# A perceiver block: a second, transposed copy of the context, 64-row slot inputs with early bias loads, and position heads side by side

**Trace summary.** The page is one execution under the profiler, slowest core; times in us unless marked ns, Lnnn a source line. Parts: engine busy times, 40 slices in busy tenths (PEclk is TensorE's granted clock), DMA queues, the critical chain, the costliest instruction groups (busy, mean ns, idle before and its releaser), DMA issues. The chain is left out here.

```text
span 561.9 us, 9046 instructions
## 1 busy us (share of the span) xinstructions
PE 492.7 (88%) x3560; PEld 342.0 (61%) x3560; DVE 285.1 (51%) x519; ACT 211.2 (38%) x403; POOL 174.8 (31%) x159
## 2 busy tenths in 40 slices
PE   7799989999987999999995698697977995699997
PEld 3377765655544778777774587565854544583454
DVE  1774025434435883343551598688657860005555
ACT  0152133423334433243430386742244651223333
POOL 0003343112002355800000544167444320006773
PEclk9969999999996999999999598988997998699999
DMA  7980001543835000155567789020000005700111
GB/s 279 333 342 0 1 0 38 220 192 150 308 141 161 9 1 0 53 163 167 162 189 225 198 199 367 17 71 1 1 1 0 0 2 143 230 1 20 38 39 56
DMA packets 21993, 63.51 MB, mean 113 GB/s; under 512 B 2368, under 2 KB 3904, under 8 KB 19776
## 3 DMA queue, kind: packets, MB, share of 16 engines
q1 hardware_dynamic: 21952, 62.95, 34.0%
HBM read 50.35 MB, written 12.58 MB: 112 GB/s over the span
## 5 line engine op out<-in xcount | busy, mean ns | idle before, releaser
L1656 POOL TENSOR_TENSOR so_lo<-so,so_hi 128x512 fp32r<-128x512 f32 x28 | 35.2, 1288 | 61.8 <-ACT so_hi L1737 61.8
L1750 DVE TENSOR_TENSOR so<-bank,M 128x512 f32<-128x512 f32 x32 | 22.1, 692 | 54.1 <-PE bank L1694 50.6
L1682 PE MATMUL bank<-SI,WR 128*128 128x256 f32 x128 | 31.0, 407 | 11.6 <-ACT Hs L1731 10.6
L1682 PEld LDWEIGHTS bank<-SI,WR 128*128 128x128 f32 x128 | 26.2, 206 | 16.8 <-ACT Hs L1731 11.0
L1023 ACT ACTIVATE qp<-bank 128x320 f32<-128x320 f32 x32 | 22.3, 805 | 29.2 <-PE bank L884 29.2
L547 PEld LDWEIGHTS bank<-ident,ctx 128*128 128x128 f32 x256 | 27.8, 141 | 8.2 <-issue 7.0
L980 DVE COPY qp<-bank 128x320 f32<-128x320 f32 x32 | 22.0, 774 | 19.7 <-PE bank L884 19.7
L547 PE MATMUL bank<-ident,ctx 128*128 128x128 f32 x256 | 30.1, 275 | 1.6 <-PEq L268 0.9
L1737 ACT ACTIVATE so_hi<-so 128x512 fp32r<-128x512 f32 x32 | 20.2, 633 | 29.7 <-PE bank L1712 18.3
L1546 PE MATMUL bank<-d_bd,XN 128*128 128x512 f32 x64 | 30.5, 621 | 1.0 <-DVE SI L1602 1.0
L606 DVE COPY ctxT<-bank 128x512 f32<-128x512 f32 x32 | 22.0, 689 | 17.5 <-PE bank L547 17.2
(11 more groups left out here) (243 smaller groups left out, 1134.4 us busy)
## 6 DMA issues: line engine op xcount, KB each, us to landing
ctx<-in_ctx SPq DMA_DIRECT2D x16, 1024.0 KB, 6.9
scr_c2p<-qp SPq DMA_DIRECT2D x8, 640.0 KB
scr_p2c<-qp SPq DMA_DIRECT2D x8, 640.0 KB
c2p<-scr_c2p SPq DMA_DIRECT2D x16, 256.0 KB, 4.0
p2c<-scr_p2c SPq DMA_DIRECT2D x32, 128.0 KB, 4.2
WR<-in_w SPq DMA_DIRECT2D x1, 4096.0 KB, 13.7
X<-in_x SPq DMA_DIRECT2D x1, 2048.0 KB, 11.3
XN<-in_w SPq DMA_DIRECT2D x1, 2048.0 KB, 18.5
```

Of the source, the lines that this page charges most:

```text
L1656: eng.tensor_tensor(so_lo[n % NSO][:, :], so[n % NSO][:, :], so_hi[n % NSO][:, :].bitcast(F32), ALU.subtract).then_inc(ready, 1)
L1682: last = pe.matmul(bank[e % 4][:, 0:B * SL], W1[:, e, c, :], SI[:, c, e, :, :], start=(c == 0), stop=(c == NC - 1))
L1750: dve.tensor_tensor(so[n % NSO][:, :], bank[g][:, :], b2x[:, g, :], ALU.add).then_inc(so_ready, 1)
```

**Starting point.**

| what | value |
|---|---|
| median of 3 runs | 560.51 us (559.08 to 564.01) |
| the profiled execution | 563.65 us, span 561.9 us |
| TensorE matmuls busy | 492.7 us, 88% |
| VectorE / ScalarE / GpSimd busy | 285.1 / 211.2 / 174.8 us |
| mean granted clock of TensorE | 0.939 |
| transfers | 63.51 MB, mean 113 GB/s |
| context stage on TensorE | from 74.86 to 172.8 us |
| routing and first expert layer on TensorE | 420.4 to 506.2 us |

**Computes.**

```python
# 1: cross attention
q = layernorm(x) @ Wq.T + bq;  k, v = split(ctx @ Wk.T + bk)
p = softmax(where(mask, -inf, q @ k.T))
x = x + (p @ v) @ Wfc.T + bfc
# 2: self attention with relative positions, 16 heads of 32
s = q @ k.T / sqrt(96) + take(q @ pos_k.T, rel) / 8 + take(k @ pos_q.T, rel).T / 8
x = x + softmax(s) @ v @ Wo + bo
# 3: soft mixture of 16 experts with 16 slots each
logits = einsum('bnd,des->bnes', unit(layernorm(x)), unit(mu))
dispatch, combine = softmax(logits, over experts), softmax(logits, over experts and slots)
slot_in = einsum('bnd,bnes->besd', xn, dispatch)
h = gelu(einsum('besd,edh->besh', slot_in, w1) + b1)
slot_out = einsum('besh,ehd->besd', h, w2) + b2
x = x + einsum('besd,bnes->bnd', slot_out, combine)
```

**Change tried.** A second copy of the context, transposed on the host before the launch, is an input; the transposes and their copies go, both copies are loaded, and scores, probabilities, attention and its transposes get two banks each and run one tile further apart. Tiles 1 and 2 of the untransposed copy are loaded from the context block on, since their buffers exist only there. Slot inputs are two products of 64 rows and 256 columns per chunk, from a dispatch matrix without zeros. Biases and the first half of w2 are loaded in the routing block, the second half after the last slot input. The position heads are interleaved by the matmul's PSUM address rather than by the copy. A bias product is summed on VectorE.

```diff
...
-                ctx = [sb01(f"ctx{u}", [P, 2, KB, D]) for u in range(3)]
+                ctxT = [sb01(f"ctxT{u}", [P, 2, NC, KEYS]) for u in range(3)]
+                ctx0 = sb01("ctx0", [P, 2, KB, D])
...
+                def load_ctxT(sp, t):
+                    for b in range(2):
+                        sp.dma_start(ctxT[t % 3][:, b, :, :], a["ctxT"][2 * t + b]).then_inc(ctxT_loaded[t % 3], 16)
+
+                def load_first(sp):
+                    load_ctxT(sp, 0)
+                    load_ctx(sp, ctx0, 0)
+                    load_ctxT(sp, 1)
+                    load_ctxT(sp, 2)
...
-    spread = sb("xattn_bias_spread", [P, 3, NC, P])
+    spread = sb("xattn_bias_spread", [P, 3, NC, 32])
+    bias_prod = sb("bias_prod", [P, NC])
+    bias_dot = sb("bias_dot", [P, 1])
...
-            for c in range(NC):
-                last = pe.matmul(bank[7][:, 0:2], spread[:, 1, c, :], spread[:, 0, c, 0:2],
-                                 start=(c == 0), stop=(c == NC - 1))
-            last.then_inc(fold_done, 1)
+            pe.wait_ge(dot_ready, 2)
+            pe.matmul(bank[7][:, 0:1], ones[:, :], bias_dot[:, :], start=True, stop=True).then_inc(fold_done, 1)
...
-                    dve.tensor_scalar(spread[:, k, c, :], ones[:, :], cols[:, k, c:c + 1], None,
+                    dve.tensor_scalar(spread[:, k, c, :], ones[:, 0:32], cols[:, k, c:c + 1], None,
                                       ALU.mult).then_inc(spread_ready, 1)
+            dve.tensor_tensor(bias_prod[:, :], cols[:, 0, :], cols[:, 1, :], ALU.mult).then_inc(dot_ready, 1)
+            dve.wait_ge(dot_ready, 1)
+            dve.tensor_reduce(bias_dot[:, :], bias_prod[:, :], AX_X, ALU.add).then_inc(dot_ready, 1)
...
+    ctx = [ctx0] + [sb(f"ctx{u}", [P, 2, KB, D]) for u in (1, 2)]
...
-    turn_banks, s_bank, p_bank, o_bank, at_bank = bank[0:4], bank[4], bank[5], bank[6], bank[7]
-
-    turned = sem("ctx_turned")
-    turned_read = [sem("ctx_turned_read_dve"), sem("ctx_turned_read_act")]
+    s_banks, p_banks, o_banks, at_banks = bank[0:2], bank[2:4], bank[4:6], bank[6:8]
...
+            for t in (1, 2):
+                load_ctx(sp, ctx[t], t)
             for t in range(3, T):
+                sp.wait_ge(scores_done, t - 2)
+                load_ctxT(sp, t)
                 sp.wait_ge(pv_done, t - 2)
-                load_ctx(sp, t)
+                load_ctx(sp, ctx[t % 3], t)
             load_projection_weights(sp)
...
-            def turn_context(t):
-                pe.wait_ge(ctx_loaded[t % 3], 32 * (t // 3 + 1))
-                for i in range(NB):
-                    b, c = i // NC, i % NC
-                    n = (NB * t + i - 4) // 2 + 1
-                    if NB * t + i >= 4:
-                        pe.wait_ge(turned_read[i % 2], n)
-                    for k in range(KB):
-                        last = pe.transpose(turn_banks[i % 4][:, k * P:(k + 1) * P],
-                                            ctx[t % 3][:, b, k, c * P:(c + 1) * P], ident[:, :])
-                    last.then_inc(turned, 1)
-
             def scores(t):
-                if t:
-                    pe.wait_ge(sm_ready, t)
-                for e in range(2):
-                    pe.wait_ge(turned_read[e], 4 * (t + 1))
+                pe.wait_ge(ctxT_loaded[t % 3], 32 * (t // 3 + 1))
+                if t >= 2:
+                    pe.wait_ge(sm_ready, t - 1)
                 for c in range(NC):
                     for b in range(2):
-                        last = pe.matmul(s_bank[64 * b:64 * b + 64, :],
+                        last = pe.matmul(s_banks[t % 2][64 * b:64 * b + 64, :],
                                          QT[:, c, t * P + 64 * b:t * P + 64 * b + 64],
-                                         ctxT[t % 2][:, b, c, :], start=(c == 0), stop=(c == NC - 1))
+                                         ctxT[t % 3][:, b, c, :], start=(c == 0), stop=(c == NC - 1))
                 last.then_inc(scores_done, 1)
 
             def turn_probs(t):
                 pe.wait_ge(prob_ready, t + 1)
-                if t:
-                    pe.wait_ge(probT_ready, t)
-                transposes(pe, p_bank, prob[t % 2], KB).then_inc(prob_turned, 1)
+                if t >= 2:
+                    pe.wait_ge(probT_ready, t - 1)
+                transposes(pe, p_banks[t % 2], sm[t % 2], KB).then_inc(prob_turned, 1)
 
             def attend(t):
+                pe.wait_ge(ctx_loaded[t % 3], 32 * (t // 3 + 1))
                 pe.wait_ge(probT_ready, t + 1)
-                if t:
-                    pe.wait_ge(att_ready, t)
+                if t >= 2:
+                    pe.wait_ge(att_ready, t - 1)
                 for k in range(KB):
                     for b in range(2):
-                        last = pe.matmul(o_bank[64 * b:64 * b + 64, :],
+                        last = pe.matmul(o_banks[t % 2][64 * b:64 * b + 64, :],
                                          probT[t % 2][:, k, 64 * b:64 * b + 64],
                                          ctx[t % 3][:, b, k, :], start=(k == 0), stop=(k == KB - 1))
                 last.then_inc(pv_done, 1)
 
             def turn_attended(t):
                 pe.wait_ge(att_ready, t + 1)
-                if t:
-                    pe.wait_ge(AT_ready, t)
-                transposes(pe, at_bank, att[t % 2], NC).then_inc(att_turned, 1)
-
-            for t in range(T + 2):
-                if t < T:
-                    turn_context(t)
                 if t >= 2:
-                    turn_attended(t - 2)
-                if 1 <= t <= T:
-                    turn_probs(t - 1)
+                    pe.wait_ge(AT_ready, t - 1)
+                transposes(pe, at_banks[t % 2], att[t % 2], NC).then_inc(att_turned, 1)
+
+            for t in range(T + 3):
                 if t < T:
                     scores(t)
                 if 1 <= t <= T:
-                    attend(t - 1)
+                    turn_probs(t - 1)
+                if 2 <= t <= T + 1:
+                    attend(t - 2)
+                if t >= 3:
+                    turn_attended(t - 3)
...
-                    for i in range(0, NB, 2):
-                        dve.wait_ge(turned, NB * t + i + 1)
-                        dve.tensor_copy(ctxT[t % 2][:, i // NC, i % NC, :], turn_banks[i % 4][:, :]
-                                        ).then_inc(turned_read[0], 1)
...
-                    at = W * head_place(g)
                     for h in range(4):
                         rows = slice(32 * h, 32 * h + 32)
-                        last = pe.matmul(bank[h][:, at:at + W], tile_tokens(n, g, rows), pos[k][rows, g, lo:lo + W],
+                        at = (bank[h][:, 0:4 * W].rearrange("p (w q) -> p q w", q=4)[:, head_place(g), :] if k == 0 else
+                              bank[h][:, 0:4 * W].rearrange("p (x w r) -> p r x w", x=2, r=2)[:, g % 2, g // 2, :])
+                        last = pe.matmul(at, tile_tokens(n, g, rows), pos[k][rows, g, lo:lo + W],
                                          start=True, stop=True)
...
-                    write(qp[n % NU][:, :].rearrange("p (w q) -> p q w", q=H)[:, 4 * h:4 * h + 4, :],
-                          src.rearrange("p (q w) -> p q w", q=4)).then_inc(qp_read[e], 1)
+                    write(qp[n % NU][:, :].rearrange("p (w q) -> p w q", q=H)[:, :, 4 * h:4 * h + 4],
+                          src.rearrange("p (w q) -> p w q", q=4)).then_inc(qp_read[e], 1)
                 else:
-                    write(qp[n % NU][:, :].rearrange("p (x w r) -> p r x w", x=2, r=8)[:, 2 * h:2 * h + 2, :, :],
-                          src.rearrange("p (r x w) -> p r x w", r=2, x=2)).then_inc(qp_read[e], 1)
+                    write(qp[n % NU][:, :].rearrange("p (x w r) -> p x w r", x=2, r=8)[:, :, :, 2 * h:2 * h + 2],
+                          src.rearrange("p (x w r) -> p x w r", x=2, r=2)).then_inc(qp_read[e], 1)
...
+    W2 = [AT[:, :, :].rearrange("p c n -> p (c n)").rearrange("p (e n) -> p e n", e=8), XN[:, :, :]]
...
+            @block.sync
+            def _(sp):
+                sp.dma_start(b1c[:, :], a["b1c"]).then_inc(eb_loaded, 16)
+                for g in range(EG):
+                    sp.dma_start(b2x[:, g, :], bass.AP(a["b2"].tensor, 4 * g * D, [[D, 4], [0, 32], [1, D]])
+                                 ).then_inc(eb_loaded, 16)
+                sp.dma_start(W2[0], w2[:, 0:8, :]).then_inc(w2_loaded[0], 16)
+                sp.wait_ge(si_done, NC * T)
+                sp.dma_start(W2[1], w2[:, 8:16, :]).then_inc(w2_loaded[1], 16)
...
                 def slot_inputs(t):
-                    pe.wait_ge(dbd_ready, 2 * (t + 1))
+                    pe.wait_ge(dispT_ready, t + 1)
                     for c in range(NC):
-                        if t:
-                            if c == 0:
-                                pe.wait_ge(si_read[0], t)
-                            else:
-                                pe.wait_ge(si_read[1], (NC - 1) * (t - 1) + c)
```

(129 more changed lines are left out.)

18 lines of the change are left out of this document (4 added, 14 removed).

**After the run.** Change in run time: -6.9%.

The kernel takes 522.99 us (520.98 to 524.09, four runs), against 560.86 us before on the same chip: 37.9 us less, a ratio of 0.9307 with a 95% interval of 0.9271 to 0.9344. The profiled execution spans 522.3 us instead of 561.9.

What follows compares the result with a forecast made beforehand. Transfers and TensorE were taken to bound the context stage, late biases the experts' start, and TensorE, then VectorE, routing. Gains of 9.5 + 13 + 5 + 0.5 = 28 us gave 532.5 us, range 524 to 543.

Steps and rivals of the forecast that it cites:

- the rate of a full queue: Context stage: 4.2 MB a tile at 342 GB/s takes 12.3 us, so transfers set the pace; 9.5 us gained.
- the tail: Context stage: scores to turned result behind the last loaded piece, some 14 us, a little more if gaps lower the clock.
- the sum of 28: Whole kernel: 9.5 us from context, 13 from experts, 5 from routing and 0.5 from the bias fold.
- The expert wait: First expert layer: biases loaded during routing remove 10.6 us of TensorE idle time and about 2.5 of low clock.
- Routing: Routing steps: two 64-row products halve 3.6 us of slot inputs; VectorE then limits near 3.8 us a step, 5 us gained.
- The zero for the position heads: Position heads: copies get shorter, but TensorE never waits for them, so 0 us gained.
- The 0.5 us of the bias fold: Bias fold: the shorter fold gains 0.5 us.
- The strongest rival: Context stage: doubled traffic starves TensorE at half clock, 16 us a tile, stage grows by 35, 577 us; slower overall 0.03.

**Why the prediction was right in direction and too small.**

**The main cause.** The kernel went from 560.86 to 522.99 us, and the largest part is the context stage. With that part alone put back (one copy, transposes on TensorE, the longer bias fold) the kernel takes 541.21 us, 18.2 us longer, and the stage 100.1 us instead of 82.75. In the stage TensorE is busy for 25.2 us less, since the transposes are gone, and idle for 7.8 us more, since it now waits for transfers. What keeps these waits small is above all the stage's start: the transposed copies of the first three tiles are loaded while the queries are computed. They had landed by 49.0 us; in the kernel before, the queue was empty from 42 us to the context stage. With two of these copies loaded at the stage's start instead, the kernel takes 534.5 us, 11.5 us longer. After the third tile, transfers have taken the place of the transposes: 10.95 us a tile against 11.5. With one batch of the transposed copy left out from the fourth tile on, TensorE waits 4.9 us for it instead of 11.8 and the kernel takes 515.62 us. The rest is the biases (532.74 us with them late, 9.8 us longer) and the slot inputs (530.6 us as one wide product, 7.6 us longer). With the position heads (0.4 us) the parts put back one at a time make 36.0 us of the 37.9.

**The step that failed: the rate of a full queue.** The prediction saw rightly that the doubled traffic, not TensorE, would pace the stage, but took "the 342 GB/s that a full queue reached" from a slice of the page, hence 12.3 us a tile, 74 us for the 25.2 MB, and a gain of 9.5 us. The queue wasn't full in that slice: its DMA share was 0.83. From 25 to 39 us the same trace shows 411 GB/s at a share of 1.00, and after the change it shows 425 GB/s from 80 to 90 us. At 425, 4.2 MB take 9.9 us and 25.2 MB 59 us. Not all of that difference came back: the 25.2 MB took 68.5 us, since the queue ran nearly dry each time before the next loads came through it (3.0 to 4.6 us between landings there, 2.5 within a row of loads). That this comes of the order of issue, in which a transposed copy stands behind a load that waits for its buffer, is read from the trace; no run changed the order. The other part of the miss is the tail. The forecast put some 14 us, "a little more" at low clock, behind the last piece; that piece landed at 144.06, TensorE didn't wait for it, and its last matmul of the stage ended 12.1 us later. Together the stage gained 17.4 us in the trace instead of 9.5, the largest part of the 9.9 us by which the sum of 28 fell short of 37.9.

The Trainium skill, "DMA: Bandwidth & Descriptors", section Bandwidth, lists 425 GB/s for a transfer of 16 MB into SBUF and 341 for one of 1 MB, both issued from GpSimd. The trace agrees with the first, 425 GB/s from 80 to 90 us, though each of these transfers is of 1 MB and issued by SyncE: they stood in the queue one behind the other.

**The expert wait was right.** Before, TensorE stood idle for 10.6 us in the first expert layer, until the biases for the activation had come, and then ran at a lower clock. Forecast for loading them during routing were 13 us, the 10.6 of idle time and about 2.5 of low clock; the stage lost 13.8, of which 3.2 are matmuls at full clock (27.86 us instead of 31.02), and the wait is gone. With the biases loaded after the last slot input the kernel takes 9.8 us longer; there they still start 4.7 us ahead of the layer, not at its start as before, so the run gives back less than the whole.

**Routing was right in mechanism, small in size.** Forecast were 5 us from the two 64-row products, 8.2 came in the trace, and one wide product costs 7.6. The old step of 4.4 us a tile was read from one pair of products; the steps alternate between 4.76 and 4.38, and 4.57 is their mean. VectorE is the busiest engine now, 17.2 us of 20 from 412 to 432 us, and in each step TensorE waits for it, but a step is 3.9 us. The forecast was 3.8, partly by luck: the 17.1 us in about five steps that it was read from make 3.4. What it left out is the first tile, whose product ran into the low clock: 5.07 us before, 2.53 after, 5.71 with the wide product.

The Trainium skill, "TensorEngine Tiling (Array Packing)", section Available Configurations, lists two tiles for an array cut into pieces of 64 rows by 128 columns. The trace agrees: the eight products of 64 rows and 256 columns have as many columns in all as four of 128 rows and 512, and take 2.00 us a tile where those took 3.60, so they ran two at a time.

**The zero for the position heads was right.** Put back alone they give 523.35 us: copies that got 36 and 42% shorter (774 to 494 ns, 805 to 465) on engines that TensorE doesn't wait for there. **The 0.5 us of the bias fold** (the product that sums the folded biases) doesn't show: that product shrank from 1.05 to 0.38 us, and TensorE then stood idle for 7.62 us before its next transposes instead of 5.29.

**The strongest rival**, that the doubled traffic starves TensorE and leaves it at half clock for 577 us, came only in traces: one tile's scores took 5.09 us instead of 3.65, at a granted clock that began at 0.50, and the stage's mean was 0.98. It is nearer than it looks: with two transposed copies loaded later four tiles' scores ran so, 7.9 of the 13.0 us that this stage grew, at a mean of 0.88.

What stays open: the stages of projections (2.0 us shorter) and norms (1.2 longer) and the queries (first context matmul between 72.7 and 75.8 us in the profiles) moved by about as much as a stage differs between profiles (the projections last 134.8 us in the run with the context part put back, 133.0 in the kernel after, with the same code); no run tested them.

**What to carry to other kernels.**

A rate read from a slice of fixed width is a rate of the queue only if the slice's DMA share is 1: narrow the stretch until it is, and take it for the same kind of load (222 GB/s at a share of 1.17 while the mask was loading, 425 for the context). Then ask whether the queue will stay full: with pauses for buffers the context came at a mean of about 367 GB/s. When work of a full engine is traded for traffic, look for the time in which the queue is empty: 4.2 MB that were loaded there cost 11.5 us when they were loaded inside the stage, while for the later tiles transposes were only exchanged for transfers, 10.95 us for 11.5. And a load issued at the stage that needs it costs its wait, its issue at the stage's border, and the clock after the wait.

**What the runs showed that was not expected.**

Loads of 1 MB queued one behind the other reached 425 GB/s, a quarter above the slice average that the forecast used. Issuing the late bias loads (2.6 us on SyncE for four of them) held up the border between two blocks: 4.70 us of idle time on TensorE against 1.44, ended 0.45 us after SyncE's last issue. And waits cost a second time by the clock: with two transposed copies loaded late, scores behind waits of 3.7 to 5.3 us took 5.35 to 6.47 us instead of 3.65, 9.4 us on top of 17.0 us of waiting. The length of the wait alone doesn't decide it: in the kernel after, scores behind 3.48 us took 3.65 us at a granted clock of 1.00; with the position heads put back, scores behind 3.30 us took 5.19 at a clock that began at 0.50.
